# Diagonal quadrants of a block swap copied by GpSimd, in a graph-attention layer on eight cores

**Trace summary.** How to read it: one execution, slowest core, us unless ns; L and a number is a source line. 1 busy time by engine, 2 the same in 40 slices (tenths; PEclk the granted TensorE clock), 3 DMA queues, 4 the chain that set the end, 5 groups by cost and what they waited for, 6 DMA issues and landing times.

```text
span 246.1 us, 4600 instructions; the slowest of 8 cores (236.4 to 246.1 us)
## 1 busy us (share of the span) xinstructions
PE 213.0 (87%) x1478; PEld 159.3 (65%) x1478; DVE 170.1 (69%) x438; ACT 154.9 (63%) x361; POOL 65.1 (26%) x73
## 2 busy tenths in 40 slices
PE   7999999968599998999975399978997877698995
PEld 7988888746258866875753157745884556376774
DVE  3851059999938699589834388769867987249463
ACT  2456177578728967987886148756884697358520
POOL 3437341171007013414562008010431201003010
PEclk9999999997979999999999689999999999799999
DMA  6985997798604885977899957956998788400013
GB/s 138 347 243 130 219 259 159 174 205 200 153 3 111 197 193 131 207 168 159 158 190 213 209 129 236 213 138 149 206 208 199 173 232 201 105 0 1 3 45 128
DMA packets 19127, 40.15 MB, mean 163 GB/s; under 512 B 4000, under 2 KB 4256, under 8 KB 18976
## 3 DMA queue, kind: packets, MB, share of 16 engines
q1 hardware_dynamic: 19104, 39.86, 68.7%
HBM read 10.49 MB, written 2.10 MB: 51 GB/s over the span
## 4 chain that ended last, share of the span: by engine, by line
PE 45%; SPq 19%; DVE 16%; DMA 8%; issue 8%; ACT 2%; POOLq 0%; POOL 0%; DVEq 0%; ACTq 0%
SPq L401 15%; PE proj_ps L488 14%; PE o_ps L637 10%; DMA swapped<-turned 8%; PE s_ps L592 7%; DVE ring L733 6%; DVE turned L746 4%; PE t_ps L600 4%; SPq L414 4%; PE o_ps L646 3%; PE s_ps L567 2%; PE t_ps L610 1%; PE s_ps L488 1%; DVE stats L688 1%; PE s_ps L506 1%
## 5 line engine op out<-in xcount | busy, mean ns | idle before, releaser
L896 ACT ACTIVATE ring<-ring,neg_max 128x512 f32<-128x512 f32 x128 | 92.3, 721 | 39.5 <-DVE neg_max L733 39.1
L733 DVE CUSTOM_DVE_ANT_0 ring<-s_ps,adj_sb 128x512 f32<-128x512 f32 x128 | 83.9, 677 | 21.3 <-PE s_ps L592 17.4
L592 PE MATMUL s_ps<-qk_stack 96*128 96x512 f32 x128 | 58.8, 473 | 3.2 <-DVE neg_max L733 3.0
L600 PE MATMUL t_ps<-ident,ring 128*128 128x128 f32 x288 | 44.2, 277 | 5.4 <-ACT pT L902 5.1
L600 PEld LDWEIGHTS t_ps<-ident,ring 128*128 128x128 f32 x288 | 35.2, 142 | 16.6 <-ACT ring L896 8.4
L746 DVE STREAM_TRANSPOSE turned<-ring 128x512 f32<-128x512 f32 x56 | 38.0, 697 | 10.9 <-DMA swapped<-turned 10.9
L592 PEld LDWEIGHTS s_ps<-qk_stack 96*128 96x128 f32 x128 | 24.1, 194 | 15.5 <-DVE neg_max L733 9.4
L751 DVE COPY pT<-t_ps 128x512 f32<-128x512 f32 x25 | 17.3, 691 | 17.9 <-PE t_ps L600 17.9
L902 ACT ACTIVATE pT<-t_ps 128x512 f32<-128x512 f32 x39 | 22.6, 581 | 2.8 <-PE t_ps L600 2.8
L896 ACT ACTIVATION_READ_ACCUMULATOR ring<-ring,neg_max 128x1 f32 x128 | 24.3, 190 | 0.0
L996 POOL TENSOR_TENSOR r_row<-r_small 128x512 f32<-128x512 f32 (+2 forms) x10 | 8.8, 885 | 53.6 <-DVE r_small L768 53.6
(11 more groups left out here) (113 smaller groups left out, 366.5 us busy)
## 6 DMA issues: line engine op xcount, KB each, us to landing
swapped<-turned SPq DMA_DIRECT2D x112, 128.0 KB, 2.3
qk_stack<-qk_parts SPq DMA_DIRECT2D x96, 128.0 KB, 2.4
rows<-in_x SPq DMA_DIRECT2D x8, 256.0 KB, 5.3
adj_sb<-in_adj SPq DMA_DIRECT2D x8, 256.0 KB, 9.3
v_first<-in_x SPq DMA_DIRECT2D x8, 256.0 KB, 3.7
out<-v_first SPq DMA_DIRECT2D x7, 256.0 KB, 2.1
turned<-in_wv SPq DMA_DIRECT2D x1, 1024.0 KB, 8.2
wo_stage<-in_wo SPq DMA_DIRECT2D x4, 256.0 KB, 7.5
```

The costliest lines, as they stand in the source:

```text
L592: nc.tensor.matmul(s_ps[:, g % (AHEAD + 1), :], stack[:, 0, j, nt * P:(nt + 1) * P], stack[:, 1, j, :], start=True, stop=True).then_inc(sc ...
L600: mm = nc.tensor.transpose(t_bank("p", g)[:, m * P:(m + 1) * P], ring[:, g % RING, m * P:(m + 1) * P], ident[:, :])
L733: nc.vector.tensor_tensor_reduce(ring[:, g % RING, :], s_ps[:, g % (AHEAD + 1), :], adj_sb[:, nt, :], -2.0, 3e38, ALU.add, ALU.min, neg_ma ...
L896: nc.scalar.activation(ring[:, g % RING, :], ring[:, g % RING, :], ACT.Exp, bias=neg_max[:, g % UNITS:g % UNITS + 1], scale=-1.0, accum_ou ...
```

**Starting point.**

- time before, median of 2 runs: 246.78 us (246.05 to 247.51)
- time of the profiled execution: 247.91 us
- span in it, slowest core (core 6): 246.1 us
- spans of the eight cores: 236.4 to 246.1 us
- busy: PE, DVE, ACT, POOL: 213.0, 170.1, 154.9, 65.1 us (87, 69, 63, 26%)
- chain that ended last, by engine: PE 45%, SyncE's queue 19%, DVE 16%, DMA 8%, issue 8%
- of it, issues of the swap (L401) and the landing of `swapped`: 15% and 8%
- 112 swap DMAs: 128 KB each, 2.3 us median from issue to landing

**Computes.**

```python
# x, adj: (16, 512, 512) f32; 16 heads of width 32; scale = 512 ** -0.5
h = relu(layernorm(x))
q, k, v = split_heads(h @ Wq.T), split_heads(h @ Wk.T), split_heads(h @ Wv.T)
a = einsum('bhnd,bhmd->bhnm', q, k) * scale + 2 * adj[:, None]
a = where(any(a != 0, -1), a, -inf)
p = softmax(a);  p = where(isnan(p), 0, p)
o = einsum('bhnm,bhmd->bhnd', p, v)          # heads joined again
out = x + o @ Wo.T
```

**Modification.** Of the 16 quadrant moves of a swap, the four with i == r stay on their partitions. These are now copied from `turned` to `swapped` by GpSimd, at slot 10 of the chunk, and the twelve others remain DMAs; whoever waited for the swap now waits for both (`swap_done`). In SyncE's order two loads of Wo move behind `exchange(3)` and `fill_stack(1, 1)`, the residual loads of sample 0 behind `exchange(4)`, and `load_residual(1, 0)`, `store(0, 1)`, `store(0, 2)` and `store(0, 3)` change their places against `exchange(5)` and `exchange(6)`. The tables of slots for q, k, v, h, Wo and the output tiles have new numbers.

```diff
-QK_PLAN = {(0, 1): ((-3, (5, 5, 2), 0, 1), (-1, (2, 5, 5), 2, 3)),
...
-           (1, 3): ((83, (1, 0, 0, 2, 0, 0, 5, 4), 91, 92), (91, (3, 2, 3, 2, 2), 96, 96))}
+QK_PLAN = {(0, 1): ((-3, (6, 4, 2), 0, 1), (-1, (3, 4, 5), 2, 3)),
...
+           (1, 3): ((89, (2, 5, 2, 3), 93, 94), (92, (0, 3, 3, 3, 2, 1), 98, 98))}
-V_PLAN = {(1, 0): (22, (4, 0, 0, 5, 3), 27), (1, 1): (26, (1, 3, 2, 3, 2, 1), 32),
-          (1, 2): (42, (1, 2, 3, 3, 2, 1), 48), (1, 3): (47, (2, 3, 3, 3, 1), 52)}
+V_PLAN = {(1, 0): (26, (8, 4), 28), (1, 1): (28, (2, 3, 3, 2, 2), 33),
+          (1, 2): (43, (1, 3, 3, 3, 2), 48), (1, 3): (48, (3, 3, 2, 4), 52)}
-O_PLAN = {(0, 0): (75, (3, 2, 3, 3, 1), 80), (0, 1): (79, (1, 3, 2, 3, 3), 84),
-          (0, 2): (95, (1, 2, 3, 3, 3), 100), (0, 3): (99, (1, 0, 0, 2, 0, 0, 4, 5), 107)}
+O_PLAN = {(0, 0): (80, (5, 4, 3), 84), (0, 1): (83, (5, 0, 0, 2, 0, 0, 4, 1), 91),
+          (0, 2): (98, (4, 5, 0, 0, 2, 0, 0, 1), 106), (0, 3): (105, (4, 4, 3, 1), 109)}
-HT_PLAN = ((17, 18, 19), (18, 19, 20), (19, 20, 21), (21, 22, 23))
+HT_PLAN = ((19, 20, 21), (20, 21, 22), (22, 23, 24), (23, 24, 25))
-ROUND_WO_AT = (53, 54, 61, 62)
+ROUND_WO_AT = (53, 54, 77, 78)
+
+KEEP_AT = 10
...
+        def swap_done(engine, n):
+
+            for r in range(QUADS):
+                engine.wait_ge(exchanged[r], n * (QUADS - 1) * 16)
+            engine.wait_ge(kept, n * QUADS)
...
                 for r in range(QUADS):
                     for i in range(QUADS):
-                        sp.dma_start(by_quad[1][r * BLOCK:(r + 1) * BLOCK, i], by_quad[0][i * BLOCK:(i + 1) * BLOCK, r]).then_inc(
-                            exchanged[r], 16)
+                        if i != r:
+                            sp.dma_start(by_quad[1][r * BLOCK:(r + 1) * BLOCK, i], by_quad[0][i * BLOCK:(i + 1) * BLOCK, r]).then_inc(
+                                exchanged[r], 16)
...
             fill_stack(1, 0)
-            load_wo(2)
-            load_wo(3)
             load_adj(1, 0)
             load_adj(1, 1)
             exchange(3)
             load_adj(1, 2)
             load_adj(1, 3)
             fill_stack(1, 1)
+            load_wo(2)
+            load_wo(3)
+            exchange(4)
             for nt in range(NT):
                 load_residual(0, nt)
-            exchange(4)
+            fill_stack(1, 2)
             store(0, 0)
+            exchange(5)
             store(0, 1)
-            fill_stack(1, 2)
-            exchange(5)
             fill_stack(1, 3)
+            load_residual(1, 0)
+            exchange(6)
             store(0, 2)
-            load_residual(1, 0)
+            store(0, 3)
             load_residual(1, 1)
-            store(0, 3)
-            exchange(6)
             load_residual(1, 2)
             load_residual(1, 3)
...
+            def keep_diagonal(n):
+
+                pool.wait_ge(blocks_T, (n + 1) * HALF)
+                if n == 0:
+
+                    for k in "qk":
+                        pool.wait_ge(w_first_lo[k], 1)
+                        pool.wait_ge(w_lo_done[k], 1)
+                else:
+
+                    pool.wait_ge(pv, weighed(n - 1, 2))
+                now = n * CU + KEEP_AT
+                for done, which in ((q_lo_done, 0), (k_lo_done, 1)):
+                    pool.wait_ge(done, 1 + sum(both[which][3] <= now for both in QK_PLAN.values()))
+                if n:
+                    pool.wait_ge(r_done, n)
+                    pool.wait_ge(oT_lo_done, n)
+                if n == 0:
+                    pool.wait_ge(rstd_done, NT + 2)
+                if now > ROUND_WO_AT[0]:
+                    pool.wait_ge(w_lo_done["o"], sum(at <= now for at in ROUND_WO_AT))
+                for r in range(QUADS):
+                    quad = slice(r * BLOCK, (r + 1) * BLOCK)
+                    nc.gpsimd.tensor_copy(by_quad[1][quad, r], by_quad[0][quad, r]).then_inc(kept, 1)
+                pool.wait_ge(kept, (n + 1) * QUADS)
```

More of the change, by code:

```diff
@@ L159, in graph_attention @@
         wo_in = [sem(f"wo_in{i}") for i in range(WO_STAGES)]
+        kept = sem("kept")
         exchanged = [sem(f"exchanged{r}") for r in range(QUADS)]
@@ L293, in pT_free @@
             if n == last and nt < 2:
-                for r in range(QUADS):
-                    engine.wait_ge(exchanged[r], n * QUADS * 16)
+                swap_done(engine, n)
             elif n:
@@ L620, in weigh_v @@
                 if blocks:
-                    for r in range(QUADS):
-                        pe.wait_ge(exchanged[r], (n + 1) * QUADS * 16)
+                    swap_done(pe, n + 1)
                 else:
@@ L742, in turn_blocks @@
                 if n and u == 0:
-                    for r in range(QUADS):
-                        dve.wait_ge(exchanged[r], n * QUADS * 16)
+                    swap_done(dve, n)
                 nc.vector.transpose(turned_by_unit[:, u], ring[:, g % RING, :]).then_inc(blocks_T, 1)
@@ L1059, in _ @@
                     inverse_deviation(1, 2, 2)
+                if slot % CU == KEEP_AT and slot < last * CU:
+                    keep_diagonal(slot // CU)
 INPUTS = ("x", "adj", "wq", "wk", "wv", "wo")
```

**Outcome.** Change in run time: -6.5%.

The kernel takes 231.57 us (median of 11 runs, 229.65 to 232.59), against 247.38 us for the kernel before in the runs beside it: ratio 0.9353, 95% interval 0.9318 to 0.9388. That is 15.8 us less. Every ratio with its interval compares undisturbed executions alone, since in some executions one die runs at a lower clock and takes longer; the medians are of all executions. The profiled execution took 231.21 us, its slowest core (core 1) spans 229.4 us, the others 225.0 to 229.3.

A forecast was written before the change was run, and what follows sets the result against it. The swap of turned blocks was taken to bound the second half. About 12 of 14.2 us of waits plus nearly 2 us of slow matmuls, counted as 9 of the 14 us, gave 238 us, range 233 to 244.

The forecast's parts named there:

- about 12 of 14.2 us of waits: PE's waits for swaps of chunks 3 to 6: all 7.0 us at chunk 3, most of the other 7.2.
- nearly 2 us of slow clock: Matmuls behind chunk 3's stall took 634 ns against 379 later; nearly 2 us to be gained there.
- the discount: Over the whole gain: contention, later Wo rows and other engines' work, PE at 87%, leave 9 of the 14 us.
- the short waits: PE's waits for swaps in chunks 4 to 6: 2.5 us of issues cover two of 1.7 and most of 3.7.
- The issues: SyncE's queue, each swap: 4 of 16 issues go, about 0.63 us each, so 2.5 us.
- The landing of chunk 3's swap: Fewer issues and bytes, two Wo loads no longer ahead: lands about 8 us earlier, covering the whole 7.0 us.
- 1.2 us a copy and 5 us for four: GpSimd's added copies of 32x1024 per swap, below the 7.6 us of twelve issues, on an engine busy 26%.
- The feared side: Late GpSimd copies, ScalarE held by Wo loads: about 1 us lost per chunk, near 250 us; slower by over 2%: 0.05.

**Why the prediction was wrong in size.**

**Main cause of the measured 15.8 us.** The kernel stood still in its second half until swapped blocks landed. SyncE needed about 10 to 11 us to issue the 16 DMAs of a swap. In the heaviest swap, that of chunk 3, the last of them landed 9.8 us after its issue began, in a stretch in which the DMA engines were 99% busy; Wo and adj loads of 1 MB had been issued just ahead of the swap's 2 MB. Copying four quadrants on GpSimd, and nothing else, brought the kernel from 246.75 to 234.10 us, 12.65 of the 15.8. Of what the copies save, giving SyncE four DMAs of 2 KB a swap back cost 6.6 us, and giving only the bytes back, by DMAs that GpSimd issues, 8.1 us.

**Direction and place: right.** The forecast named the swaps as the bound, above all that of chunk 3, for which PE stood idle for 7.0 us. On the same core (core 6) PE's 14.2 us of waits for swaps are zero after the change, and its time between units 64 and 72 fell from 18.4 to 11.9 us.

**The step that failed: the discount.** The forecast summed about 12 of 14.2 us of waits and nearly 2 us of slow clock, and then counted only "9 of the 14 us", because contention and the other engines' work, with PE at 87%, would then set the pace. That did not happen: 15.8 us came. The waits were time in which PE and DVE both stood still, and removing them shortened the span by their full length. PE had waited 7.4 to 14.2 us for swaps on the eight cores, and the spans became 11.2 to 19.8 us shorter; on seven cores the gain is more than the wait, on the eighth they are equal within 0.1 us (12.6 and 12.7). A busy share of 87% is an average; in the stretch of the stall PE was busy 11.1 of 18.4 us. Without that discount the sum of 14 us would have given 233 us, where the forecast was 238 (range 233 to 244); the time, 231.57, lies 1.4 us below that edge. For the other 1.8 us there are terms that the sum did not have or had too small.

**Terms left out or too small.** The sum took only waits for the swap. On core 6 DVE also waited 3.8 us for the first adj tile of sample 1, which stood behind the two Wo loads and behind a queue already late by its sixteen issues. That wait was in the trace of the kernel before, and the diff takes those Wo loads from ahead of it. Ending it alone would hardly have shortened the kernel, as DVE would then have waited longer for the swap (this is argued from the trace and was not tried); it counts because the swap now lands about 10 us earlier. From unit 48 to unit 72 core 6 took 43.4 us before and 33.3 us after, 10.1 us less, where the forecast counted 7.0. The wait is gone after; with sixteen DMAs and the loads put back it returned for up to 1.8 us on a core. The slow clock cost about 4.0 us of PE's busy time on this core, not 2: its busy time from unit 48 to the end fell from 120.0 to 116.0 us at nearly the same work, with a granted clock of 0.81 and 0.96 in two stretches before and of 1.00 throughout after. The new tables got no term and the places of the stores only a share of the short waits, and that did little harm: with sixteen DMAs and the loads ahead of the swaps they are worth 4 us (242.75 against 246.75), but beside the copies, with the loads ahead of the swaps, nothing that shows (235.35 us with them, 234.10 without).

**Sizes of the parts.** The issues: on core 6 sixteen took 10.1 to 11.1 us and twelve 7.5 to 7.9, so about 2.5 us less a swap, as forecast, and 3.5 us less at chunk 3. The landing of chunk 3's swap: it was forecast 8 us earlier than the 139.3 us of before, about 131 us; PE begins its product at 129.4 us with no wait, so it was about 10 us earlier or more. GpSimd: forecast 1.2 us a copy and 5 us for four, measured 1.04 and 4.3, on core 6 always done before the last of the twelve issues. The feared side (slow copies, and ScalarE waiting for the Wo loads that now come later) did not occur: no wait of ScalarE for them shows on any core after.

**Parts that overlap.** The copies alone gave 12.65 us, the rest of the change alone 9.5, both 15.8. The copies are worth 12.65 us in the kernel before, 7.4 with the new tables and places of stores in it (242.75 to 235.35), and 5.7 with the loads moved as well (237.25 to 231.57): each measure shortens the same waits, and leaves less for the next. The loads moved together with the copies, in the old tables, were not tried, so how much of the last 2.5 us (234.10 to 231.57) the loads bring and how much the tables is open.

The Trainium skill, DMA: Bandwidth & Descriptors, section "Issuing engines are not separate DMA queues", says that DMAs run on the same 16 engines whichever engine starts them, and that issuing from several "will only save the time on the sequencer". The run with the quadrants moved by DMAs from GpSimd agrees: it spared SyncE the issues but kept all bytes, and took 242.19 us against 234.10 for the copies and 247.09 for the kernel before. The section adds that the time to initiate is usually small relative to the DMA. Here it is not, and the measurement decides: one issue holds SyncE for 0.59 us, and the sixteen of a swap took 10.1 to 11.1 us, where a swap DMA lands 2.3 us (median) after its issue.

**What to carry to other kernels.**

When two engines stand still for the same transfer, do not scale the idle time by the busy share of either: here the whole of it was gained. Then look for other waits fed by the same queue. Count a DMA twice, once for its issue (0.56 to 0.59 us on SyncE here, for 2 KB as for 128 KB) and once for its bytes; here a copy on an idle engine saved both, a DMA from another engine only the first. Put loads that nobody needs yet behind the transfers that somebody is about to wait for, and expect less of each further measure once the queue has room: the copies gave 12.65 us alone and 5.7 beside the rest.

**What the runs showed of the hardware.**

After the change the granted clock sets one core apart: core 1, the slowest, spans 3.1 us more than core 6. In the windows from 140 us on, the two had nearly the same work; PE was busy 1.91 and 1.66 of 4 us in the first. Core 1's clock then fell to 0.50, the lower level (1.2 GHz), for the next 4 us, and core 6 stayed at 1.00. First core 1, then core 6:

```profile
140.00:144.00 4.00, 1.91 (x13) 1.25 (x11) 2.83 (x9) 4.00 (x11) 3.73 (x5) 0.95 1.06 211
144.00:148.00 4.00, 3.74 (x12) 3.10 (x13) 1.91 (x5) 3.34 (x9) 4.00 (x4) 0.50 1.03 213
```

```profile
140.00:144.00 4.00, 1.66 (x12) 1.28 (x12) 2.51 (x7) 4.00 (x11) 3.74 (x5) 1.00 1.03 243
144.00:148.00 4.00, 4.00 (x24) 3.42 (x25) 1.91 (x5) 4.00 (x11) 4.00 (x4) 1.00 1.02 209
```

The 80th unit starts at nearly the same time on both (142.85 and 142.53 us), the 88th 3.2 us later on core 1 (159.16 and 155.96). Why one core kept its clock was not tried.

GpSimd's 29.1 us of new copies did not slow DVE's instructions in a way that shows: the block transpositions of DVE took 697 ns in the mean before and after, its passes over the scores 677 and 677.
